# An expert layer's weight loads: one more expert of the last column chunk cast ahead of time, in two pieces

### What is the reference?

```python
h = layernorm(x)
Q, K, V = split(h @ W_in.T + b_in)            # each 2048 wide
Q, K = rope(Q), rope(K)                       # on the first 1024 features
A = sum over tokens of (K / |K|) * V          # per batch
x = x + (A * Q) @ W_out.T + b_out + h

h = layernorm(x)
top_w, top_i = top_k(h @ gate_w.T, 2); top_w = softmax(top_w)
x = x + h + sum over the 2 experts e of a token: top_w * (h @ expert_w[e] + expert_b[e])
```

### What was edited?

`CAST_FROM` of the last chunk falls from 3 to 2, so that expert 2 of chunk 4 has a bfloat16 copy too, and its load reads that copy. Its two pieces are put at the end of the list, and are not issued with the rest before chunk 0 but within chunk 0, behind the scatters of slots 15 and 18 and ahead of the loads for chunk 1 that stand at those slots.

```diff
@@ -36,9 +36,11 @@
 RS = 16 * 416 * 2
 EARLY = [2, 5, 8, 11]
 LATE = [7, 15, 17, 18, 19, 20, 21, 22]
-CAST_FROM = [4, 4, 3, 3, 3]
+CAST_FROM = [4, 4, 3, 3, 2]
 CAST = [(c, e) for c in range(NC) for e in range(CAST_FROM[c], NE)]
-PIECES = [(c, e, h) for c, e in CAST for h in range(2)]
+PIECES = [(c, e, h) for c, e in sorted(CAST, key=lambda a: a == (4, 2)) for h in range(2)]
+
+HELD = [15, 18]
 NSTG = 4
 NG = 4
 OWN = 10
@@ -1201,7 +1203,7 @@
         g.wait_ge(self.d_xi[1], 48)
         piece()
         g.wait_ge(self.d_xi[3], 32)
-        while left:
+        while len(left) > len(HELD):
             piece()
         for i in range(4):
             g.wait_ge(self.d_x1[i], 64)
@@ -1234,6 +1236,8 @@
                                      bounds_check=lim_y, oob_is_err=False).then_inc(self.stored(n), 16)
                 if c == 0 and j + 8 < NS:
                     gather(j + 8)
+                if c == 0 and j in HELD:
+                    piece()
                 if c < NC - 1:
                     if j in EARLY:
                         load(c + 1, EARLY.index(j), 0)
```

### What did one profiled run look like?

How to read it: one execution, slowest core, us unless ns; L and a number is a source line. 1 busy time by engine, 2 the same in 40 slices (tenths; PEclk the granted TensorE clock), 3 DMA queues, 4 the chain that set the end, 5 groups by cost and what they waited for, 6 DMA issues and landing times.

```text
span 1229.1 us, 17645 instructions; the slowest of 8 cores (1206.7 to 1229.1 us)
## 1 busy us (share of the span) xinstructions
PE 1084.5 (88%) x5963; PEld 550.3 (45%) x5963; DVE 401.5 (33%) x862; ACT 304.5 (25%) x360; POOL 235.0 (19%) x290
## 2 busy tenths in 40 slices
PE   1899999999999999999899993777999599699792
PEld 1444444444444444444344442444655355355461
DVE  5465323223844444531036666211100000100023
ACT  4566424442000000121134431222311111211220
POOL 2000110000111010001000001344333333433441
PEclk9999999999999999999999996788999799899896
DMA  9998999999999999999979997899499989998996
GB/s 236 249 245 172 132 127 146 128 121 150 136 123 143 121 143 124 135 171 148 128 229 212 231 191 260 288 188 222 153 262 244 330 196 241 303 230 228 320 337 237
DMA packets 59313, 245.21 MB, mean 200 GB/s; under 512 B 11658, under 2 KB 22093, under 8 KB 50400
## 3 DMA queue, kind: packets, MB, share of 16 engines
q0 software_dynamic: 30272, 131.85, 66.3%
q1 hardware_dynamic: 24928, 75.53, 19.1%
q10 hardware_dynamic: 4032, 36.70, 9.1%
HBM read 358.24 MB, written 83.62 MB: 360 GB/s over the span
## 4 chain that ended last, share of the span: by engine, by line
PE 60%; DMA 25%; issue 4%; another core or an unknown queue 3%; DVE 3%; ACT 3%; POOL 1%; DVEq 1%; SPq 0%; ACTq 0%; POOLq 0%
PE ps L336 41%; DMA yd<-stg,dst 16%; PE ps L384 7%; PE ps L503 6%; DMA wr<-w_q 3%; DMA xs<-x_all 3%; DMA ring<-e_wb 2%; PE ptr L466 2%; PE ptr L503 1%; ACT stg L675 1%; DMA bo<-b_o 1%; PE ptr L398 1%; DMA xg<-x2d,idx 1%; DMA fin<-yd 1%
## 5 line engine op out<-in xcount | busy, mean ns | idle before, releaser
L336 PE MATMUL ps<-xlnT,wr 128*128 128x512 bf16 x2560 | 558.9, 380 | 14.0 <-ACT xlnT L550 7.6
L336 PEld LDWEIGHTS ps<-xlnT,wr 128*128 128x128 bf16 x2560 | 250.3, 98 | 317.8 <-issue 22.4
L503 PE MATMUL ps<-ring,xg 128*128 x1264 | 243.2, 347 | 16.6 <-DMA ring<-e_w,wid 7.9
L503 PEld LDWEIGHTS ps<-ring,xg 128*128 128x128 bf16 x1264 | 125.9, 100 | 117.6 <-issue 31.5
L1232 POOL DMA_INDIRECT yd<-stg,dst x115 | 119.0, 1034 | 252.2 <-ACT stg L675 225.7
L384 PE MATMUL ps<-wo,yT 128*128 128x512 bf16 x512 | 113.4, 379 | 1.3 <-ACT yT L621 1.3
L675 ACT ACTIVATE stg<-ps,gs 128x416 f32<-128x416 f32 (+1 forms) x79 | 46.9, 601 | 177.9 <-DMA yd<-stg,dst 130.7
L1087 DVE TENSOR_TENSOR xc<-xc,y 128x832 f32<-128x832 f32 x10 | 10.3, 1025 | 242.5 <-DMA y<-yd 211.0
L503 PE MATMUL ptr<-ring,xg 128*128 x384 | 73.7, 347 | 17.4 <-DMA ring<-e_w,wid 17.4
L805 DVE SCALAR_TENSOR_TENSOR pb<-ps,bcol,kT 128x512 bf16<-128x512 f32 x64 | 47.9, 750 | 110.6 <-PE ps L336 110.6
L384 PEld LDWEIGHTS ps<-wo,yT 128*128 128x128 bf16 x512 | 48.7, 98 | 57.3 <-issue 1.7
(11 more groups left out here) (180 smaller groups left out, 699.3 us busy)
## 6 DMA issues: line engine op xcount, KB each, us to landing
e_wb<-e_w POOLq DMA_DIRECT2D x36, 832.0 KB, 39.5
ring<-e_wb ACTq DMA_DIRECT2D x16, 1664.0 KB, 9.8
xs<-x_all SPq DMA_DIRECT2D x16, 1024.0 KB, 13.6
y<-yd SPq DMA_DIRECT2D x20, 416.0 KB
wr<-w_k POOLq DMA_DIRECT2D x16, 512.0 KB, 37.6
wr<-w_v POOLq DMA_DIRECT2D x16, 512.0 KB, 29.2
wo<-w_o POOLq DMA_DIRECT2D x4, 2048.0 KB, 63.1
wr<-w_q POOLq DMA_DIRECT2D x16, 512.0 KB, 19.4
```

What stands on the lines that cost most here:

```text
L336: mm = te.matmul(ps[:, :], self.wr[w_buf(seq)][:, dc, :], xh[:, dc, lo:lo + CH], start=(dc == 0), stop=(dc == ND - 1))
L503: te.matmul(ps[:, 0:W], self.xg[j][:, dc * 128:(dc + 1) * 128], self.ring[:, bass.ds(v - self.RB, W * 2)].bitcast(BF16), start=(dc == 0), ...
```

### How long did it take before?

| what | before |
|---|---|
| median time (us) | 1232.8 |
| time of the runs (us) | 1232.19, 1232.8, 1242.79 |
| span of the profiled execution, slowest core (us) | 1229.1 |
| spans of the 8 cores (us) | 1206.7 to 1229.1 |
| TensorE busy | 1084.5 us, 88% |
| GpSimd's queue, share of the 16 DMA engines | 66.3%, 131.85 MB |
| HBM read, written | 358.24 MB, 83.62 MB |
| the chain that ended last | TensorE 60%, DMA 25% |

### Did it help?

Run time stayed within half a per cent, up by 0.50%.

| what | before | after |
|---|---|---|
| median time (us) | 1232.8 | 1240.4 |
| ratio to before, with its 95% interval | | 1.0050 (1.0029 to 1.0071) |
| span of the profiled execution, slowest core (us) | 1229.1 (core 5) | 1238.7 (core 1) |
| GpSimd's queue | 66.3%, 131.85 MB | 66.9%, 133.94 MB |
| HBM written | 83.62 MB | 85.20 MB |

The kernel became slower by 0.5%, which is 6.2 us of 1232.8 (3.6 to 8.8). The medians are of 20 runs each and hold a few disturbed ones; the ratio leaves those out.

The account below looks back on a forecast made before the run. TensorE was taken to wait for stages and weights through nearly always full DMA queues. A gain of 4 to 5 us less 1 to 2 us of delay made about 3 us faster: 1230 us, range 1223 to 1237.

Parts of the forecast that it names:

- The cheaper load gives 4 to 5 us: Chunk 3: expert 2 of chunk 4 loaded as bfloat16 takes 7 us of transfer away, of which 4 to 5 reach the end.
- The transfer it was to save, 7 us: Chunk 3: the load's hold on the engines falls from about 11.5 us to about 4.5 us, at 349 GB/s.
- The two pieces take 11.5 us of the engines: Chunk 0, behind slots 15 and 18: the two pieces cost the same 11.5 us as the float32 load.
- The rate taken for them, 136 GB/s: Slices 5 to 20 of the page: what lands while casts fill the queues, so 1.57 MB take about 11.5 us.
- There are 16.7 us of idle DMA time to hide them in, so 1 to 2 us are left over: Chunk 0, behind slots 15 and 18: engines busy 0.25 of 15 us and 0.50 of 11 us; delay charged, 1 to 2 us.
- the hole: Chunk 0, behind slots 15 and 18: 16.7 us in which the DMA engines were taken to be idle.
- The second piece runs into a late load of chunk 1 behind it in the queue: Issued near 876 us, it meets that load in the same queue; 1 to 2 us charged for delay reaching chunk 1.
- The rival, 1237 us: Second piece stalls chunk 1 for its full 6 us, passed through three chunks, load's gain lost; no chance of its own given.

### Why was the prediction wrong?

The main cause of the measured 0.5% is the transfer of the two added pieces. With the pieces alone the kernel took 12.0 us more (7.8 to 16.3); with the bfloat16 load alone it took 4.6 us less (1.2 to 7.9). The sum, 7.4 us, stands against 6.2 us measured for the change (3.6 to 8.8). The prediction said 1230 us, about 3 us faster, and the kernel took 1240.4.

Where the time goes is seen in two waits, worked out from the traces (us, mean of 8 cores, one execution of each kernel). The first is TensorE's for gathered tiles, from slot 15 to slot 22 of chunk 0; the second is ScalarE's for scatters, so that a stage comes free, from there to slot 7 of chunk 1:

| kernel | TensorE for gathers | ScalarE for scatters |
|---|---|---|
| before | 1.1 | 8.0 |
| changed | 3.7 | 22.2 |
| pieces alone, nothing reads them | 1.8 | 19.8 |
| bfloat16 load alone | 1.8 | 7.2 |
| changed, both pieces ahead of chunk 0 | 1.9 | 6.9 |
| before, with two plain copies of as many bytes on SyncE's queue | 7.3 | 15.4 |

With the pieces it is ScalarE's waits in chunk 1 that grow. TensorE's waits for gathers with the pieces alone are no longer than with the load alone.

Step by step:

- *The cheaper load gives 4 to 5 us.* This held: 4.6 us with the load alone. In the traces the gap between scatters 12 and 13 of chunk 3 fell from 9.7 to 3.8 us in the changed kernel. The transfer it was to save, 7 us, came out too: with the load alone the DMA engines were busy for 6.7 us less.
- *The two pieces take 11.5 us of the engines.* Too low. Between the scatter of slot 15 of chunk 0 and that of slot 7 of chunk 1 the DMA engines were busy for 49.8 us before (mean of 8 cores), 63.0 with the pieces alone and 66.8 in the changed kernel: 13 to 17 us more. The rate taken for them, 136 GB/s, is a mean over a stretch that mixes pieces with casts from memory into the core's own buffers. A piece goes back to memory, and so is a read of 1.57 MB and a write of 0.79 MB. Busy time can also grow because transfers under way together slow each other; the traces don't tell the two apart.
- *There are 16.7 us of idle DMA time to hide them in, so 1 to 2 us are left over.* This is the step that failed most: in place of 1 to 2 us the pieces alone cost 12.0. I read the hole from core 5, the slowest core of the page, which was the exception, and from 860 us on, though its scatter of slot 15, behind which the first piece is issued, came at 866: about 3.4 us of the 16.7 were over by then. Between its scatters of slots 15 and 22 it had 13.2 us idle; the other seven had 5.6 to 9.1, and the mean was 7.4. The changed kernel used up 5.6 us of that (1.8 are left), and the rest of the work lengthened the stage: by 11.3 us from slot 15 of chunk 0 to slot 7 of chunk 1, which is where the kernel lost time. The hole alone doesn't turn the sign: 11.5 less 7.4 leaves 4.1, against a gain of 4 to 5. With the 13 to 17 us of the step above it does, as 6 to 10 are left over.
- *The second piece runs into a late load of chunk 1 behind it in the queue.* There is no such load, only an empty one. From the reference's inputs, the rows of experts 0 to 3 end by slots 3, 6, 8 and 10 at the latest on all cores, and the early place is taken where they end within 3, 6, 9 and 12. So every core loads all four early, and the late ones move nothing. What waits longer with the pieces are the scatters of chunk 1 and, on core 1, the four loads on ScalarE's queue (17.3 us to landing, 10.4 before).
- *The rival, 1237 us, by a delay passed on through full chunks with the gain lost at the end.* It had the passing on right (12.8 us of delay still stood at slot 12 of chunk 3 with the pieces alone), but sized the stall at 6 us, by the wrong transfer, and let the gain go: the gain was real, and the loss was 12 us. Its sum doesn't close either: 6 us on 1232.8 with nothing gained is 1238.8 and not 1237.

Windows of four cores before, all from 852 to 885 us, show how far core 5 stood from its neighbours (DMA share and GB/s are the last two numbers; cores 3, 4, 5 and 6 in this order):

```profile
852.00:885.00 33.00, 32.15 (x237) 19.70 (x236) 3.46 (x5) 10.05 (x14) 12.72 (x13) 1.00 0.82 227
...
852.00:885.00 33.00, 32.35 (x238) 19.95 (x239) 3.49 (x6) 11.31 (x17) 13.73 (x14) 1.00 0.72 263
...
852.00:885.00 33.00, 30.97 (x249) 19.88 (x250) 6.22 (x9) 12.18 (x16) 12.27 (x12) 0.95 0.50 127
...
852.00:885.00 33.00, 31.61 (x236) 19.37 (x234) 3.46 (x5) 10.04 (x14) 13.71 (x14) 1.00 0.81 241
```

Core 5 reached slot 15 at 866 us, the others between 838 and 856, so it was in its hole while they were already in the loads for chunk 1.

That the transfer costs this much without GpSimd's queue and without a cast, and at another place too, is shown by two runs. With plain float32 copies of the same number of bytes, read and written at the same slots but issued by SyncE, the kernel took 16.6 us more. And with the pieces moved ahead of chunk 0 it took 16.5 us more, gain included: the first scatter came 18 us later, although the engines had been idle for 13.3 us between 600 us and there.

There is a simple sum that would have told the sign. The DMA engines were busy for 96% of the span before (mean of 8 cores), so a byte more finds little idle time. The page counts 441.86 MB over 1229.1 us, but it counts both places of each load of experts 0 to 3, of which one moves nothing; without those 48.5 MB (4 x 3.41 in chunk 1, 3 x 3.41 + 1.70 in chunks 2 and 3 each, 3 x 3.15 + 1.57 in chunk 4) it is 393.4 MB, or 320 GB/s. The change adds 4.73 MB and saves 1.57. At 320 GB/s that is an estimate of 14.8 us for the pieces and 4.9 us for the load, before holes: the runs gave 12.0 and 4.6. With the mean hole of 7.4 us taken off in full, the pieces would cost 7.4 and the change 2.5: the sign is right, but both are under the measured intervals (7.8 to 16.3, and 3.6 to 8.8). So the hole seems worth less than its length here, and the sum with it is a lower estimate. By this count a copy that is made in a full stretch and read once can't pay. The float32 weights are read all the same, and the write and the second read come on top. It could pay only by moving work out of a full stretch into idle time that is long enough, and 7.4 us were not.

The Trainium skill, page "HBM Reference", section "Specifications (TRN2)", says that two cores which share a memory stack get about 358 GB/s each when both stream. By that figure the 4.73 MB would take 13.2 us, an estimate; the pieces measured 12.0. The 320 GB/s worked out above stay under it.

What stays open is which part of the path is full. The runs changed memory bytes and the engines' busy time together, so whether the 16 DMA engines or the memory behind them set the pace was not separated. Also open is why the plain copies cost a little more than the pieces did; their intervals overlap. And it is open what takes the 2.7 us that the changed kernel gives back at the end of chunk 3. With the load alone that stretch lost 0.5 us against before, with the pieces alone 3.2, with the pieces ahead of chunk 0 3.7, with the plain copies 1.5, each in one trace.

### What carries over to other kernels?

When transfers are moved into a hole, measure the hole on every core between the same two events and take the mean, not the slowest core's page: that core may be the one with the unusual hole. Count what is moved as bytes read plus bytes written over the kernel's mean rate. That sum without the hole (14.8 us) and with it (7.4) stood on either side of the 12.0 measured, so forecast between the two and don't credit the hole in full. An intermediate copy from memory to memory adds a write and a read, so a copy that is read once has to find nearly all of its time idle.

### What did the runs show of the hardware?

- A DMA on a second queue delays those issued earlier on the first. With the two copies on SyncE's queue, the gathers that GpSimd had issued before them held TensorE up for 7.3 us (mean of 8 cores), against 1.1 us without the copies, and the gap from slot 17 to slot 18 of chunk 0 was 11.7 us, against 4.8.
- An indirect load whose rows are all out of bounds moves nothing. On core 5 of the kernel before, the DMA share was 0.15 in the 7.5 us behind such a load (the late place of expert 1, which had been loaded early), issued at 867.43 us. At 54 GB/s some 0.4 MB landed in that stretch, where a load of this size that moves lands 1.70:

```profile
867.50:875.00 7.50, 7.50 (x65) 4.85 (x63) 1.38 (x2) 3.05 (x4) 2.98 (x3) 1.00 0.15 54
```

- The page's line of HBM bytes counts such loads in full. The bfloat16 load saves 1.57 MB of reading once, yet with it alone the line fell by 3.14 MB, from 358.24 to 355.10, once for each of its two places.
